# Reordering four things in a fused attention and ternary feed-forward kernel: copies, casts, a transpose and a scale

### Which function is being tuned?

```python
# per sequence: x is 2048 x 1024
Q, K, V = x @ Wq, x @ Wk, x @ Wv
w = softmax(where(causal, Q @ K.T / 32, -inf))
x = layernorm(x + w @ V)

def bit_linear(x, w):          # 8-bit activations per token, ternary weights
    xq = clip(round(x * s), -128, 127) / s    # s = 127 / max|x| of the token
    wq = clip(round(w * g), -1, 1) / g        # g = 1 / mean|w|, over the whole matrix
    return xq @ wq.T

h = bit_linear(x, w1)                          # 1024 -> 4096
h = silu(depthwise_conv1d(h, conv_w, conv_b))  # three taps along the tokens
x = layernorm(x + bit_linear(h, w2))           # 4096 -> 1024
```

### What was edited?

ScalarE copies all four of its products of the first half of M ahead of the last three key casts. It copies both value halves of a slot ahead of the normalization, where one stood behind it. In slots with two weight pieces the SyncE queue issues the transposes ahead of the two loads; in other slots the order stays. VectorE works out the token scales of the first feed-forward unit in slot 56 and not in slot 63. Nothing else differs, and the work is the same.

```diff
--- before.py
+++ after.py
@@ -382,10 +382,14 @@
                 if t == 0:
                     w.wait_ge(*slot("xt", 1))
                     load_piece(0)
+
+                if len(slot_pieces(t)) == 2:
+                    transpose_p(t)
                 for _u in slot_pieces(t):
                     next_piece += 1
                     load_piece(next_piece)
-                transpose_p(t)
+                if len(slot_pieces(t)) < 2:
+                    transpose_p(t)
                 if t >= 2:
                     store_xq(t - 2)
                 if t == 3 * NT + 2:
@@ -947,7 +951,7 @@
                     attention_out(t - 1)
                 if t in (NT, 2 * NT):
                     mean_sum(t // NT - 1)
-                if t == NTT - 1:
+                if t == NTT - 8:
                     unit_scales(0)
 
             for n in range(STEPS):
@@ -1061,18 +1065,16 @@
                 if n % 2 == 0:
                     w.wait_ge(S["pHead"], n + 1)
                     e.copy(head_place(u), bank(n % 8)).then_inc(S["aHead"], 1)
-                if n in (0, 2, 4):
-                    key_cast(5 + n // 2)
+                if n == 6:
+                    for k in range(5, 8):
+                        key_cast(k)
             for t in range(NTT + 1):
                 before, behind = slot_order(t)
                 units = before + behind
-                early = 1
-                for u in units[0:early]:
+                for u in units[0:2]:
                     ring_out(u)
                 if t >= 2:
                     x_norm(t - 2)
-                for u in units[early:early + 1]:
-                    ring_out(u)
                 if t < NTT:
                     L = 128 * (t % NT + 1)
                     w.wait_ge(S["vS"], 3 * t + 3)
@@ -1085,7 +1087,7 @@
                                  ).then_inc(S["aS"], 1)
                 if t >= 2:
                     x_store(t - 2)
-                for u in units[early + 1:]:
+                for u in units[2:]:
                     ring_out(u)
                 for kind, m in slot_pieces(t):
                     if kind == "A":
```

### What did one profiled run look like?

One profiled execution on the slowest core, in us unless ns is written; L12 is line 12 of the kernel. 1 busy time (PEld: TensorE's weight loads), 2 busy tenths in 40 slices (PEclk: granted clock), 3 DMA queues, 4 the chain that ended last, 5 costly groups with the idle time before them and its releaser, 6 DMA issues.

```text
span 2850.5 us, 44925 instructions; the slowest of 8 cores (2842.5 to 2850.5 us)
## 1 busy us (share of the span) xinstructions
PE 2762.7 (97%) x13201; PEld 1273.1 (45%) x13201; DVE 2282.0 (80%) x2909; ACT 1592.6 (56%) x2239; POOL 539.6 (19%) x1050
## 2 busy tenths in 40 slices
PE   7999999999999988999999999999999999999997
PEld 3444444444444433444444444444444444444443
DVE  1554666587687699898998998988989989989880
ACT  2543543332332275666766666666667766667653
POOL 0100100100000011222222322222223223222221
PEclk9999999999999999999999999999999999999998
DMA  9976888786596523546655656566466555565546
GB/s 225 258 198 175 232 242 250 182 237 192 155 256 196 148 59 111 152 141 163 166 159 158 162 151 173 142 173 173 143 159 171 156 159 161 153 174 141 149 137 184
DMA packets 329343, 492.87 MB, mean 173 GB/s; under 512 B 158720, under 2 KB 175360, under 8 KB 320784
## 3 DMA queue, kind: packets, MB, share of 16 engines
q1 hardware_dynamic: 284672, 370.46, 45.1%
q0 software_dynamic: 26000, 52.43, 11.4%
q10 hardware_dynamic: 18432, 67.12, 6.0%
HBM read 381.88 MB, written 92.28 MB: 166 GB/s over the span
## 4 chain that ended last, share of the span: by engine, by line
PE 80%; DVE 8%; issue 5%; ACT 2%; DMA 2%; POOL 1%; SPq 1%; DVEq 0%; ACTq 0%; POOLq 0%
PE ps L720 27%; PE ps L699 25%; PE ps L646 7%; PE ps L628 7%; PE ps L571 6%; PE ps L562 6%; DVE H L914 2%; DVE hs L861 2%; DVE HQ L894 2%; DVE x2b L818 1%; PE ps L577 1%; DMA wst<-wk 0%; ACT H L1160 0%; DMA wst<-wq 0%; DMA stage<-w1t 0%
## 5 line engine op out<-in xcount | busy, mean ns | idle before, releaser
L699 PE MATMUL ps<-XQ,w1r 128*128 128x512 bf16 x4096 | 933.2, 381 | 8.2 <-DVE hs L861 8.0
L720 PE MATMUL ps<-w2r,HQ 128*128 128x512 fp8e4 x4096 | 925.1, 380 | 4.1 <-ACT ob L1021 3.6
L914 DVE SCALAR_TENSOR_TENSOR H<-hs,convw,H 128x512 f32<-128x512 f32 (+1 forms) x1024 | 699.0, 744 | 2.2 <-ACT H L1135 1.3
L699 PEld LDWEIGHTS ps<-XQ,w1r 128*128 128x128 fp8e4 x4096 | 401.1, 98 | 491.7 <-issue 22.0
L720 PEld LDWEIGHTS ps<-w2r,HQ 128*128 128x128 bf16 x4096 | 400.9, 98 | 484.8 <-issue 11.6
L1160 ACT ACTIVATE H<-H,convb 128x512 f32<-128x512 f32 x512 | 340.4, 712 | 338.3 <-DVE H L914 338.1
L861 DVE TENSOR_TENSOR hs<-ps,sxb 128x1024 f32<-128x1024 f32 x256 | 312.0, 1219 | 106.7 <-PE ps L699 103.5
L1135 ACT ACTIVATE H<-hs,convw 128x512 f32<-128x512 f32 x512 | 338.6, 708 | 43.3 <-DVE HQ L897 16.7
L486 POOL COPY hs<-carry 128x4 f32<-128x4 f32 x192 | 172.5, 898 | 960.9 <-DVE H L914 960.9
L997 ACT CAST V<-ps 128x512 bf16<-128x512 f32 x128 | 74.6, 583 | 454.8 <-PE ps L562 454.3
L927 DVE TENSOR_TENSOR macc<-macc,abuf 128x1024 f32<-128x1024 f32 x240 | 292.1, 1217 | 5.1 <-ACT abuf L1170 5.0
(11 more groups left out here) (90 smaller groups left out, 1967.0 us busy)
## 6 DMA issues: line engine op xcount, KB each, us to landing
w2r<-w2q_s SPq DMA_DIRECT2D x512, 256.0 KB, 3.0
w1r<-w1q_s SPq DMA_DIRECT2D x256, 256.0 KB, 2.9
xres<-x SPq DMA_DIRECT2D x64, 512.0 KB, 5.1
stage<-w1t SPq DMA_DIRECT2D x32, 1024.0 KB, 8.3
x_s<-x2b ACTq DMA_DIRECT2D x64, 512.0 KB, 5.3
stage<-w2t SPq DMA_DIRECT2D x32, 1024.0 KB, 7.6
ob<-x_s POOLq DMA_DIRECT2D x64, 512.0 KB, 7.7
y<-ob ACTq DMA_DIRECT2D x64, 512.0 KB, 3.8
```

Source lines behind the costliest of these rows:

```text
L699: mm = e.matmul(bank(2 * half + c), w1r[k % 8][:, cd * 256 + c * 128:cd * 256 + (c + 1) * 128], XQ[u % 2][:, cd * 512:(cd + 1) * 512], sta ...
L720: mm = e.matmul(bank(4 + 2 * q + h), HQ[:, c * 512 + tok:c * 512 + tok + 128], wc[:, h * 512:(h + 1) * 512], start=(c == 0), stop=(c == NH ...
L914: e.scalar_tensor_tensor(o[:, 0:m], hv[:, c * 514 + k:c * 514 + k + m], convw[:, 3 * ch + k:3 * ch + k + 1], o[:, 0:m], OP.mult, OP.add).t ...
```

### How long did it take before?

| | |
|---|---|
| time, three runs | 2852.05 us median (2851.41, 2852.05, 2965.4) |
| the profiled execution | 2852.13 us |
| its span, slowest core | 2850.5 us (all cores 2842.5 to 2850.5) |
| granted TensorE clock | 0.99 of full speed on every core |
| TensorE busy | 2762.7 us, 97% of the span |
| VectorE busy | 2282.0 us, 80% |
| ScalarE busy | 1592.6 us, 56% |
| GpSimd busy | 539.6 us, 19% |
| chain that ended last | TensorE 80%, VectorE 8%, issue 5%, ScalarE 2%, DMA 2% |

### What happened to the run time?

New time over old: 1.0141, so slower.

The changed kernel takes 2892.26 us (median) against 2851.73 us for the kernel before on the same chip: a ratio of 1.0141, 95% interval 1.0121 to 1.0161, so 1.4% slower, 40.5 us. It was forecast at 2880 us, 28 us slower. The profiled execution has a span of 2892.9 us on its slowest core (core 3), against 2850.5 us before (core 1). The ratios and intervals, and the medians and means of the experiments, leave out executions in which the cores of one die ran at a lower clock and the time was longer.

The account below looks back on a forecast made before the run. TensorE, 97% busy, was taken to bound the gains. Eight turns of 180 us against 138.8 gave 41 us more; less some 5 of slack and about 8 of gains, net 28 slower: 2880 us, between 2856 and 2898.

Parts of the forecast that it names:

- The ring's length: Slots 24 to 31: exponential, transposes, load, ternary, eviction, softmax, next exponential sum to 22.5 us a slot, against 17.4 before.
- a quicker load: Slots with two weight pieces: moved loads find emptier queues and land in 6 us, not 8.3; no separate chance given.
- The slack: TensorE's spare time around the exponentials of the eight slots, claimed to absorb some 5 of 41 us more.
- The rival: Eight slots: quicker loads and several microseconds of TensorE slack a slot hide the delay; 2845 us, no separate chance given.
- The gains: Head, value copies and first unit's scale: shorter waits, claimed to take about 8 us off together.
- The head's copies: Head of the kernel: product copies hold TensorE 3.4 us; moving them sooner was claimed to give 3 to 4 us.
- The value copies: Attention slots: value copies hold TensorE 6.7 us; moving them was claimed to give about 5 us.
- The early scale: First feed-forward unit: sending its scale sooner was claimed to give 0 to 3 us, since VectorE is saturated behind it.

### Why the forecast held in its main step and missed in the small ones

**The main cause is the load that was put behind the exponential.** In slots 24 to 31 the piece that VectorE makes ternary is loaded in its own slot. With the transposes ahead of that load on the SyncE queue, and the transposes waiting for the exponential, a ring closes: exponential, transposes, load, ternary, eviction, softmax, next exponential. These eight slots went from 137.9 to 178.6 us in the mean of the cores, 40.7 us more, and the kernel lost 40.5 us by medians (2851.73 to 2892.26). With the transfer order alone put on the kernel before, they took 180.7 us, and the kernel was 1.2% slower (0.95% to 1.44%), 34 or 35 us. With the old transfer order in the changed kernel they took 137.3 us, and the kernel was 0.24% slower than the one before, about 7 us. So some 34 of the 40.5 us are the transfer order's and some 7 us are the other three moves'; that the stretch alone grew by the whole 40.7 us is in part chance. With just this one load back ahead of the transposes, and the other load left behind them, they took 136.3 us, and the kernel was level with the one before (ratio 0.9999, 0.9984 to 1.0015). With the ternary taken behind the eviction, which shortens the ring to 17.7 us a turn, they took 142.1 us, and the ratio was 1.0001.

**VectorE's in-order queue closes the ring.** The eviction of the attention output does not use the weight piece, it only stands behind it. In one turn of the changed kernel TensorE had ended the values for it at 484.00 us, and the eviction started at 496.61, 0.1 us behind the end of the ternary form, for which VectorE had idled 7.82 us until the load landed. The Trainium skill, page "PSUM — Partial Sum Buffer", section "Engine vs sequencer instructions", says that the queues of ScalarE, VectorE and GpSimd are strict FIFO. This trace agrees with it: in all eight slots, on every core, the eviction started 0.1 us behind the ternary's end.

**The ring's length was forecast at 22.5 us and measured at 22.2, by errors that cancelled.** The forecast had 2.5 us for the transposes, 0.3 for the gaps, 8.3 for the load and 11.4 from the load's landing to the end of the exponential. Measured were 3.4 us for the transposes (on the slowest core six turns of 2.5 to 3.1 us and two of 5.3 and 5.5), 1.0 for the gaps, as the store of the piece before is issued in one of them, 6.6 for the load and 11.2 for the rest. That the total came out so close is luck. The forecast's 8.3 us was a median over the whole kernel, and it also held for the loads of just these slots in the kernel before (8.3 us in the mean of the cores). The load itself became quicker where it was moved: 6.5 us from issue to landing. The DMA engines' share was 0.66 in the stretch on the slowest core, and 0.86 before. That the emptier queues are the reason was not tried. The forecast had named a quicker load, of 6 us, as the strongest way to a better outcome; it nearly came, but the slower transposes and longer gaps took 1.6 us of it back.

**The slack, forecast at 5 us, was about that, and its size stays open.** The forecast let TensorE take 5 us of the delay in its own slack, so that the new transfer order would cost 36 us. Alone it cost about 35 us, with an interval of 27 to 41. From slot 32 to 63 the kernels with the new order took 2.4 us less than those with the old one (435.7 against 438.1, without the other moves) and 3.6 us less (438.2 against 441.8, with them), which is hardly more than the 1.8 us by which slots 0 to 16 differed between two chips with the same code. The rival, in which slack of several microseconds in each slot hides the ring, was never near: in these slots TensorE had been busy 134.96 of 140 us in the kernel before, so it had 5 us of slack in all eight together.

**The gains, forecast at 8 us, are the step that failed.** The forecast took the three other moves for a gain of 8 us. Without the new transfer order they made the kernel 0.24% slower (0.07% to 0.41%), about 7 us. In the mean of the cores they gained 1.0 us, and the slowest core lost the rest. From a gain of 8 us to a loss of 7 is 15 us, which covers the 12.5 us between the forecast's 28 us and the measured 40.5. Point by point:

- The head's copies: 3 to 4 us were forecast. The first exponential did come 4.7 us sooner. But the next stage then reached a weight piece that came no sooner (it landed at 70.6 us before, and at 72.9 us with the head's copies alone). ScalarE waited for the first piece (3.9 us on core 3) to take its magnitudes, with value copies queued behind, and TensorE waited for those (2.9 us on the same core, and 3.6 us on the slowest core with the head's copies alone). Slots 0 to 16 took 229.2 us with this one move and 223.5 us without, and the kernel's time did not change (ratio 1.0, 0.9989 to 1.001). In the changed kernel the 6.2 us right behind that wait ran at a granted clock of 0.72, between the two levels (1.2 and 2.4 GHz), after TensorE had stood idle. This adds to the loss but is not needed for it: with the head's copies alone the clock stayed at 1.00 behind the wait on the slowest core, and its slots 0 to 16 took 231.2 us and not 223.4.
- The value copies: about 5 us were forecast. TensorE's waits for them did go (5.9 us before, none with this move alone), but the exponential and its transposes came later, and the waits for the transposes grew from 1.5 to 10.1 us. The wait was moved and not removed. Slots 16 to 24 took 2.7 us longer with this move alone and slots 32 to 63 took 3.6 us longer, while slots 24 to 32 took 2.4 us less.
- The early scale: 0 to 3 us were forecast, and it is the one real gain. The tail behind the last exponential is 1879.1 to 1879.6 us in the four kernels that have it and 1885.5 to 1885.9 us in the four that do not, 6.4 us less. TensorE's single wait on the scale is gone. It was 4.1 us in the kernel before and 5.8 us with both value copies moved as in the changed kernel, so it makes up 5.8 of the 6.2 us between that kernel's tail and the changed kernel's (1885.8 and 1879.6). The early scale was never run alone.

**The cores lie further apart.** The forecast left this out. In the profiled executions the mean of the cores rose by 37.4 us and the slowest core by 42.4: it was 4.7 us above the mean before, and 9.7 us in the changed kernel. In three further executions of the changed kernel it was 6.9 to 7.3 us. On one and the same chip it was 7.1 us in the mean for the kernel before, 14.1 with the three other moves, and 5.3 with the transfer order alone (two executions). So it seems to go with the three moves. Which of them spreads the cores stays open: the head's copies alone spread slots 0 to 16 (226.9 to 231.2 us, where every core took 223.4 to 223.8 before), but not the ends of the cores (5.1 us above the mean, against 4.8 before on that chip), and the value copies alone gave 6.7 us in two executions.

### What carries over to other kernels?

Before a load is moved behind another instruction of its queue, look for who uses it in the same turn of the loop, and what stands behind that user on its own engine: here a transfer for which VectorE had waited 13.6 us in eight slots, without holding up the kernel, became one step of a ring of six, and each turn cost 5 us more. Sum such a ring and compare it with the loop's turn as it is; where it is longer, the difference times the turns is about the loss. Opening the ring at one step is enough: putting just the one load back took the loss of the stretch away, and so, nearly, did taking one step out of the ring. The gain at the head of a stage that was fed by full DMA engines did not last, as the transfers behind it came no sooner. And before the waits on one copy are taken for a gain, look for what the engine will wait for next: here 5.9 us of waits on value copies went, and those on the transposes grew by 8.6 us.

### What did the hardware show that was not expected?

- Two transposes were issued in 2.5 to 3.1 us in six of the changed kernel's eight slots (2.52 us at 483.15), and in 5.3 and 5.5 us in the other two, slots 26 and 30, which were the slow ones on every core. In the kernel before, with a weight load right ahead of them, they took 3.5 to 7.4 us in the eight slots on its slowest core.
- The same 1 MB load took 8.3 us from issue to landing ahead of the transposes and 6.5 us behind them (means of all cores and eight slots).
- In the kernel before, TensorE never waited in the first 16 slots, and they took 223.4 to 223.8 us on all cores. In the changed kernel one wait on a value copy of 1.9 to 4.2 us on each core went with 225.0 to 230.4 us.
- In the ring VectorE stood idle 74.6 us in all for the loads, against 13.6 us before, and TensorE's granted clock was 0.91 over the stretch. The lower clock should have cost little there by itself, as none of the ring's six steps is TensorE's and VectorE waited for its scores only once, 0.9 us; no run tried this.
